# PSUM operands for the small VectorE operations of a block with a scan and a gated expert layer

### Which function is being tuned?

```python
mod = (_silu(c) @ wmod).reshape(4, 6, 1, -1)                 # sa, ca, ga, sb, cb, gb
h = _layernorm(x) * (1 + ca) + sa                            # norm 1
# state-space layer: complex diagonal recurrence over the 1024 tokens
Bu = einsum('bld,nd->bln', h, b_bar);  h_t = h_{t-1} * a_bar + Bu_t
y = einsum('bln,dn->bld', hs, C).real + D * h
x = x + ga * (_layernorm(h + y) * gamma + beta)              # norm 2
h = _layernorm(x) * (1 + cb) + sb                            # norm 3
# expert layer: the best of 8 experts by logit, weighted with its softmax score
logits = h @ Wg + bg;  e = argmax(softmax(logits))
x = x + gb * ((silu(h @ W1[e] + b1[e]) @ W2[e] + b2[e]) * score[e])
```

### Which lines change?

PSUM bank 7, which held the ranks, becomes a scratch bank that VectorE alone writes and reads once the set-up is over. In round 1 VectorE copies the decay column, the gate's constants, the reset pattern and the rank weights of the experts into it. The scans of sequences 1 to 3 read the decay from there, the gate reads and writes its logits and its best value there. The statistics behind bn_stats are summed in another form: one reduction over both halves, two identical scalar_tensor_tensor (half the sum minus one mean, which is half the difference of the two means), of which one goes to PSUM for norm 3 and for norm 1 of the last sequence, and their product. The ranks are counted into spare columns of the gate's bank 5; as each sequence now uses the same columns, TensorE waits with the gate product of sequence g until the rank product of sequence g-1 is read (`rank_read`), and that read is moved ahead of the rest of the rank work (`own_rank`).

```diff
+        rank_at = banks[5][:, CNT:CNT + TPG * NE]
+        own = banks[7]
+        ps_sums1 = own[:, 0:16].rearrange("p (k t) -> p k t", t=TPG)
+        ps_half1 = own[:, 16:24]
+        ps_sums3 = own[:, 24:40].rearrange("p (k t) -> p k t", t=TPG)
+        ps_half3 = own[:, 40:48]
+        ps_decay = own[:, 48:49]
+        ps_iota_r = own[:, 56:64]
+        ps_lgt = own[:, 64:128].rearrange("p (t e) -> p t e", e=NE)
+        ps_best = own[:, 128:136]
+        ps_cst = own[:, 136:168].rearrange("p (g e) -> p g e", e=NE)
+        ps_reset = own[:, 168:240].rearrange("p (e t) -> p e t", t=TPG + 1)
...
             def gate(g):
+                if g >= 1:
+                    pe.wait_ge(rank_read, g)
...
-                q = lambda k: six[:, g % 2, :, k]
-                m = lambda k: small[:, g % 2, k, :]
-                step(V.tensor_tensor(m(0), q(1), q(4), ALU.add))
-                step(V.tensor_tensor(m(1), q(1), q(4), ALU.subtract))
-                step(V.tensor_tensor(m(2), q(2), q(5), ALU.add))
-                after(n[0] - 1)
-                step(V.tensor_tensor(m(3), m(1), m(1), ALU.mult))
+                step(V.tensor_reduce(sums, six.rearrange("p t (h v) -> p v t h", v=3)[:, 1:3, :, :], AX_X, ALU.add))
+                after()
+                for d in (half, small[:, 0, :]):
+                    step(V.scalar_tensor_tensor(d, sums[:, 0, :], 0.5, six[:, :, 4], ALU.mult, ALU.subtract))
+                after()
+                step(V.tensor_tensor(small[:, 1, :], half, small[:, 0, :], ALU.mult))
                 after()
-                V.scalar_tensor_tensor(m(4), m(2), 4.0 / DM, m(3), ALU.mult, ALU.add).then_inc(what, 1)
+                V.scalar_tensor_tensor(small[:, 4, :], sums[:, 1, :], 1.0 / DM, small[:, 1, :], ALU.mult, ALU.add
+                                       ).then_inc(what, 1)
...
-                    V.tensor_tensor_scan(state[:, s], col(RR).broadcast_to([P, HALF]), drive[:, s], init,
+                    decay = col(RR) if g == 0 else ps_decay
+                    V.tensor_tensor_scan(state[:, s], decay.broadcast_to([P, HALF]), drive[:, s], init,
...
-                V.tensor_tensor(lg, hg[:, g % 2, :, DM:GW], cst[:, g, :].unsqueeze(1).broadcast_to([P, TPG, NE]),
+                V.tensor_tensor(lg, hg[:, g % 2, :, DM:GW], ps_cst[:, g, :].unsqueeze(1).broadcast_to([P, TPG, NE]),
...
-                                     iota_r[:, :].unsqueeze(1).broadcast_to([P, TPG, NE]), ALU.mult))
+                                     ps_iota_r.unsqueeze(1).broadcast_to([P, TPG, NE]), ALU.mult))
...
+            def own_rank(g):
+                dve.wait_ge(rank_ps, g + 1)
+                V.tensor_tensor(rk[:, :, :], rank_at.rearrange("p (t e) -> p t e", e=NE),
+                                oh[:, g, :, 1:TPG + 1].rearrange("p e t -> p t e"), ALU.mult).then_inc(rank_read, 1)
...
+            def scratch():
+                dve.wait_ge(modb_copied, NG + 1)
+                dve.wait_ge(cst_ready, 1)
+                step(V.tensor_copy(ps_decay, col(RR)))
+                step(V.tensor_copy(ps_cst, cst[:, :, :]))
+                step(V.tensor_copy(ps_reset, reset[:, :, :]))
+                after()
...
             for r in ROUNDS[1:]:
+                if r == 1:
+                    scratch()
...
+                if r == 1:
+                    step(V.tensor_copy(ps_iota_r, iota_r[:, :]))
...
+                if there(r - 2) and r <= NG:
+                    own_rank(r - 2)
                 if there(r - 2) and r < NG:
                     ranks(r - 2)
```

More of the change, by code:

```diff
@@ L185, in adaln_block @@
         hg = sb("hg", [P, 2, TPG, GW])
-        lgt = sb("lgt", [P, TT, NE])
         lmx = sb("lmx", [P, TT])
         lwk = sb("lwk", [P, TPG, NE])
-        lbest = sb("lbest", [P, TPG])
         oh = sb("oh", [P, NG, NE, TPG + 1], BF16)
@@ L264, in adaln_block @@
         lgt_ready, oh_ready, rank_ps = sem("lgt_ready"), sem("oh_ready"), sem("rank_ps")
+        rank_read = sem("rank_read")
         lsh_ready, OB_ready = sem("lsh_ready"), sem("OB_ready")
@@ L281, in adaln_block @@
         hg_bank = lambda g, k: banks[(5, 6, 2, 3)[k]] if g == NG - 1 else banks[5 + k % 2]
-        rank_bank = banks[7]
         ROUNDS = range(-1, NG + 2)
@@ L303, in adaln_block @@
         row_bank = (5, 6, 7, 5, 1)
+        CNT = 2 * GW
+        rank_at = banks[5][:, CNT:CNT + TPG * NE]
+        count_at = banks[5][:, CNT + TPG * NE:CNT + TPG * NE + NE]
+        own = banks[7]
[9 more added lines that the diff above has]
+        ps_reset = own[:, 168:240].rearrange("p (e t) -> p e t", t=TPG + 1)
         block = ctx.enter_context(nc.Block())
@@ L525, in std_1 @@
                 act.wait_ge(stats1, g + 1)
-                nc.scalar.activation(sm[:, g % 2, 5, :], sm[:, g % 2, 4, :], ACT.Sqrt, bias=eps[:, :],
-                                     scale=0.25).then_inc(std1, 1)
+                nc.scalar.activation(sm[:, g % 2, 5, :], sm[:, g % 2, 4, :], ACT.Sqrt, bias=eps[:, :]
+                                     ).then_inc(std1, 1)
             def norm1(g):
@@ L576, in gate3 @@
                 act.wait_ge(stats3, g + 1)
-                nc.scalar.activation(sm3[:, g % 2, 5, :], sm3[:, g % 2, 4, :], ACT.Sqrt, bias=eps[:, :],
-                                     scale=0.25).then_inc(std3, 1)
+                nc.scalar.activation(sm3[:, g % 2, 5, :], sm3[:, g % 2, 4, :], ACT.Sqrt, bias=eps[:, :]
+                                     ).then_inc(std3, 1)
             def exponentials(g):
@@ L792, in count @@
                 pe.wait_ge(oh_ready, g + 1)
-                w = TPG * NE
-                nc.tensor.matmul(rank_bank[:, g * w:(g + 1) * w], upper[:, :],
+                nc.tensor.matmul(rank_at, upper[:, :],
                                  oh[:, g, :, 1:TPG + 1].rearrange("p e t -> p t e"), start=True, stop=False)
-                i = nc.tensor.matmul(rank_bank[:, g * w:(g + 1) * w], ones_b[:, :],
+                i = nc.tensor.matmul(rank_at, ones_b[:, :],
                                      ohsum[:, g, :, 0:TPG].rearrange("p e t -> p t e"), start=False, stop=True)
                 if g == NG - 1:
-                    i = nc.tensor.matmul(rank_bank[:, NG * w:NG * w + NE], ones_b[:, :],
+                    i = nc.tensor.matmul(count_at, ones_b[:, :],
                                          ohsum[:, g, :, TPG], start=True, stop=True)
@@ L946, in _, with stats, sums1 @@
             step(V.memset(reset[:, :, 0:1], 0.0))
-            def stats(g, s_in, six, small, what):
+            def stats(s_in, six, sums, half, small, what):
                 for t in range(TPG):
-                    step(V.bn_stats(six[:, g % 2, t, :], s_in(t)))
+                    step(V.bn_stats(six[:, t, :], s_in(t)))
                 after()
-                q = lambda k: six[:, g % 2, :, k]
-                m = lambda k: small[:, g % 2, k, :]
-                step(V.tensor_tensor(m(0), q(1), q(4), ALU.add))
-                step(V.tensor_tensor(m(1), q(1), q(4), ALU.subtract))
-                step(V.tensor_tensor(m(2), q(2), q(5), ALU.add))
-                after(n[0] - 1)
-                step(V.tensor_tensor(m(3), m(1), m(1), ALU.mult))
-                after()
-                V.scalar_tensor_tensor(m(4), m(2), 4.0 / DM, m(3), ALU.mult, ALU.add).then_inc(what, 1)
+                step(V.tensor_reduce(sums, six.rearrange("p t (h v) -> p v t h", v=3)[:, 1:3, :, :], AX_X, ALU.add))
+                after()
+                for d in (half, small[:, 0, :]):
[5 more added lines that the diff above has]
+                                       ).then_inc(what, 1)
+            def sums1(g):
+                return ps_sums1 if g == NG - 1 else sm[:, g % 2, 8:10, :]
             def ln1(g):
@@ L966, in ln1 @@
                     dve.wait_ge(xn_ready, 2 * (g - 1))
-                stats(g, lambda t: x[:, g * TPG + t, :], st, sm, stats1)
+                stats(lambda t: x[:, g * TPG + t, :], st[:, g % 2, :, :], sums1(g),
+                      ps_half1 if g == NG - 1 else sm[:, g % 2, 10, :], sm[:, g % 2, :, :], stats1)
             def ln1_end(g):
@@ L972, in ln1_end @@
                 after()
-                V.scalar_tensor_tensor(sm[:, g % 2, 7, :], sm[:, g % 2, 0, :], -0.5, sm[:, g % 2, 6, :],
+                V.scalar_tensor_tensor(sm[:, g % 2, 7, :], sums1(g)[:, 0, :], -0.5, sm[:, g % 2, 6, :],
                                        ALU.mult, ALU.mult).then_inc(rstd1, 1)
@@ L1129, in ln3 @@
                     dve.wait_ge(hg_ready, TPG * (g - 1))
-                stats(g, lambda t: pay[:, g * TPG + t, DM:2 * DM], st3, sm3, stats3)
+                stats(lambda t: pay[:, g * TPG + t, DM:2 * DM], st3[:, g % 2, :, :], ps_sums3, ps_half3, sm3[:, g % 2, :, :], stats3)
             def ln3_end(g):
@@ L1140, in choose @@
                 ts = slice(g * TPG, (g + 1) * TPG)
-                lg, bc = lgt[:, ts, :], lambda t: t.unsqueeze(2).broadcast_to([P, TPG, NE])
```

(24 more changed lines are left out.)

### What does the profiler show before the change?

One profiled execution on the slowest core, in us unless ns is written; L12 is line 12 of the kernel. 1 busy time (PEld: TensorE's weight loads), 2 busy tenths in 40 slices (PEclk: granted clock), 3 DMA queues, 4 the chain that ended last, 5 costly groups with the idle time before them and its releaser, 6 DMA issues.

```text
span 237.1 us, 4194 instructions
## 1 busy us (share of the span) xinstructions
PE 166.8 (70%) x1059; PEld 137.1 (58%) x1060; DVE 147.0 (62%) x462; ACT 126.0 (53%) x392; POOL 138.8 (59%) x140
## 2 busy tenths in 40 slices
PE   0918499768566675660123999999999999989910
PEld 0505187257255454550122999998998888878810
DVE  3698992895999999789950244454544454444310
ACT  3494467863962554759500656566565555545500
POOL 6980264854757425714007577777777777777730
PEclk9999958797999689777555799999999999999975
DMA  4699700000039700321974523324333333334100
GB/s 124 158 313 336 226 0 1 0 3 0 1 90 164 105 0 1 110 69 66 297 173 115 151 76 112 96 84 107 102 98 89 91 110 96 89 104 108 33 4 0
DMA packets 23095, 23.13 MB, mean 98 GB/s; under 512 B 2960, under 2 KB 19526, under 8 KB 23080
## 3 DMA queue, kind: packets, MB, share of 16 engines
q1 hardware_dynamic: 19104, 12.77, 21.6%
q0 software_dynamic: 3744, 9.79, 14.8%
q10 hardware_dynamic: 232, 0.40, 0.6%
HBM read 14.54 MB, written 8.86 MB: 99 GB/s over the span
## 4 chain that ended last, share of the span: by engine, by line
DVE 26%; PE 25%; POOL 15%; issue 13%; DMA 7%; ACT 3%; POOLq 0%; DVEq 0%; SPq 0%; ACTq 0%
PE bank L892 7%; PE bank L876 7%; DVE state L1109 4%; POOL out_x L491 4%; POOL hg L486 4%; POOL hT L486 4%; DMA rows<-pay 3%; DVE st L951 3%; DVE OB L1190 3%; PE bank L755 2%; PE bank L757 2%; DVE drive L1104 2%; DMA hT<-rows,gidx_i 2%; DMA hg<-rows,gidx_i 1%; DVE gated L1122 1%
## 5 line engine op out<-in xcount | busy, mean ns | idle before, releaser
L673 ACT ACTIVATE xn<-bank,gated 128x128 f32<-128x128 f32 x156 | 44.6, 368 | 28.4 <-PE bank L876 28.4
L491 POOL DMA_INDIRECT out_x<-gated,sidx_i x39 | 40.1, 1027 | 14.4 <-issue 11.9
L892 PE MATMUL bank<-W2s,xn 128*128 x312 | 45.2, 288 | 0.0
L876 PE MATMUL bank<-gated 128*128 128x128 f32 x312 | 44.2, 287 | 0.0
L1299 DVE COPY gated<-W1s 128x516 f32 x39 | 19.3, 494 | 34.0 <-PE bank L876 20.5
L876 PEld LDWEIGHTS bank<-gated 128*128 128x128 f32 x312 | 39.5, 199 | 0.9 <-issue 0.4
L892 PEld LDWEIGHTS bank<-W2s,xn 128*128 128x128 f32 x312 | 37.7, 191 | 2.6
L486 POOL DMA_INDIRECT hg<-rows,gidx_i x20 | 19.9, 994 | 20.7 <-DMA rows<-pay 14.9
L420 POOL TENSOR_TENSOR tabs<-state,tabs 128x512 f32<-128x512 f32 x8 | 10.4, 1300 | 24.0 <-DVE state L1109 14.1
L666 ACT COPY gated<-bank 128x128 f32<-128x128 f32 x39 | 10.4, 267 | 23.9 <-PE bank L868 23.1
L486 POOL DMA_INDIRECT hT<-rows,gidx_i x19 | 18.8, 987 | 5.8 <-issue 5.2
(11 more groups left out here) (227 smaller groups left out, 316.1 us busy)
## 6 DMA issues: line engine op xcount, KB each, us to landing
rows<-pay SPq DMA_DIRECT2D x4, 1028.0 KB, 6.4
x<-in_L_attn_u SPq DMA_DIRECT2D x4, 512.0 KB, 5.4
W1s<-in_L_ffn_W SPq DMA_DIRECT2D x8, 256.0 KB, 6.2
W2s<-in_L_ffn_W SPq DMA_DIRECT2D x8, 256.0 KB, 6.0
rows<-modb SPq DMA_DIRECT2D x4, 512.0 KB, 9.9
out_x<-gated,sidx_i POOLq DMA_INDIRECT x39, 2.3
wm<-in_L_wmod ACTq DMA_DIRECT2D x1, 384.0 KB, 3.9
hg<-rows,gidx_i POOLq DMA_INDIRECT x20, 3.1
```

Source lines behind the costliest of these rows:

```text
L491: nc.gpsimd.indirect_dma_start(out_rows, bass.IndirectOffsetOnAxis(ap=sidx_i[:, j:j + 1], axis=0), outb[j % 4], None, bounds_check=NTOK - ...
L673: i = nc.scalar.activation(hid[j.mod2][:, k, :], banks[2 + j.mod2][:, k * P:(k + 1) * P], ACT.Silu, bias=w1t[j.mod2][:, DH + k:DH + k + 1])
L876: i = nc.tensor.matmul(banks[2 + j.mod2][:, k * P:(k + 1) * P], w1t[j.mod2][:, k * P:(k + 1) * P], hTt[j.mod2][:, :], start=True, stop=True)
L892: i = nc.tensor.matmul(banks[6 + j.mod2][:, 0:DM], hid[j.mod2][:, k, :], W2s[:, bass.ds(e, 1), k, :].rearrange("p o d -> p (o d)"), start= ...
```

### What were the times without the change?

| | |
|---|---|
| median of 3 runs | 236.97 us (236.36 to 236.99) |
| span of the profiled execution | 237.1 us |
| busy: TensorE, VectorE, ScalarE, GpSimd | 166.8, 147.0, 126.0, 138.8 us |
| VectorE busy in 44 to 63, 63 to 82, 82 to 98, 98 to 118 us | 16.29, 18.38, 15.27, 17.81 us |
| GpSimd busy in the same stretches | 10.82, 12.22, 6.91, 6.02 us |
| share of the chain that ended last: VectorE, TensorE, GpSimd | 26%, 25%, 15% |
| L955, L956, L957 (sums of 8 elements), shortest and longest of 8 | 171 and 1983, 156 and 1303, 156 and 2378 ns |
| last row stores issued, first gather | 117.30, 124.34 us |

### What was expected?

The prediction took VectorE, busy 67.8 of 74 us from 44 to 118 us, to carry most of the chain. Stretching removed less copies, longer statistics and handed-on waits, 12 - 0.6 - 1.0 - 2.3, gave about 8 us: 229.0 us, range 226.0 to 233.5.

### What happened to the run time?

Faster: a run takes 3.8% less time than it did.

| | before | after |
|---|---|---|
| median | 236.98 us (236.36 to 239.03, 4 runs) | 228.25 us (226.76 to 229.20, 4 runs) |
| after over before | | 0.9616, 95% interval 0.9549 to 0.9683 |
| span of the profiled execution | 237.1 us | 224.9 us |
| reciprocal of norm 1 of sequence 2 (last step before the rounds) | 43.12 us | 41.06 us |
| last row stores issued | 117.30 us | 106.45 us |

The kernel became 8.7 us faster.

What follows compares the result with a forecast made beforehand.

Steps and rivals of the forecast that it cites:

- this mechanism: On VectorE in the rounds: two-SBUF-operand operations stand still during GpSimd's long tensor_tensor, those with a PSUM operand do not.
- operations with two SBUF operands: VectorE operations said to wait for GpSimd: two small sums 1.23 and 2.30 us against 0.16, scans 2.14 against 1.28.
- The sum of the stretching: Waits on the VectorE chain that the new operands take away, in scans, norm sums and gate: together about 12 us.
- 6.5 in the norms: Stretching of the small norm sums on the chain, said to go away: 0.8, 3.9 and 1.8 us.
- 5.7 in scans and gate: Stretching on the chain said to go away: scans 1.5 and 0.8 us, gate operations 0.7, 1.0 and 1.7 us.
- What is handed on: Eight f16 comparisons behind the ranks, reached earlier, meet GpSimd's work in rounds 2 and 3: 2.3 us taken back.
- copies and longer sums: Added VectorE work: three or four copies into the bank, about 0.6 us; longer statistics, about 0.2 us in five calls.
- The wait of the last gate product: Last gate product waits for the rank read, costing some tenths, while the last comparisons escape GpSimd.
- The part behind the rounds: Everything behind 118 us, the row stores, gathers and expert tiles, should only move forward.

Runs made afterwards that it cites:

- run 32: Not a label but a count: the kernel before, unchanged, executed 32 more times beside the follow-up kernels; medians 236.96 us (19 times) and 236.93 us (13 times).

### Why the time fell, and where the forecast of its parts missed

**The cause.** The kernel fell from 236.98 to 228.25 us, mainly because small VectorE operations and scans no longer stand still while GpSimd runs a long tensor_tensor. With the same instructions and the scratch area in SBUF instead of PSUM the kernel took 237.41 us, so without the operands' place nothing of the gain is left. With GpSimd's residual sum cut to 8 of 128 channels in the kernel before, and VectorE's list unchanged, it took 232.94 us, so GpSimd is what VectorE stood still for. Nor is PSUM quicker by itself: with GpSimd idle the scan took 1.22 to 1.23 us with its decay in SBUF too. The forecast of 229.0 us rested on this mechanism, and the total held.

**A part that came through TensorE's clock.** In the two profiled executions the rounds (the scans, norms and choices of experts of sequences 1 to 3, ahead of the row stores) shrank by 8.8 us, from 74.18 to 65.39. Of these, 1.3 us come through TensorE's clock: its readout of sequence 1 ran at 1.2 GHz before (granted clock 0.50, 0.43 us a step) and at 2.4 GHz after (1.00, 0.22 us a step). The forecast had no term for it. What the change did to VectorE in the rounds is 7.5 us, where the forecast summed to 8.1. Of the eight kernels profiled, only the kernel before and the one with just the new form of the sums had the low clock there; in both, and in no other, the first scan of sequence 1 had stood still until it took 2.73 us and TensorE had then paused for 2.2 us ahead of the readout's second half. So the low clock may itself follow from the stalled scan, but no run varied it on its own, and that is not shown. Either way the forecast did not foresee it, and this part of the agreement is luck.

The Trainium skill states the rule for the operands in "SBUF — State Buffer", section "Who interferes with whom": an instruction with two SBUF inputs contends with a GpSimd instruction that reads SBUF, one with at most one SBUF input outside the two-port modes does not. The traces agree: with a PSUM decay the scans take 1223 ns beside GpSimd, with an SBUF one up to 2731 ns; the statistics of 128 elements (one SBUF input) take 278 ns everywhere.

**Which operations stand still.** The forecast named operations with two SBUF operands, and the f16 comparisons. That was too narrow. In after a tensor_scalar over 8 float32 elements, from SBUF to SBUF with one tensor as source, took 0.80 us beside the shift (a GpSimd product in two halves of 1.25 us) and 2.27 us beside the residual (a GpSimd sum of 2.34 us), against 0.17 us alone; a copy from SBUF to SBUF took 2.33 us beside the residual and 0.18 us when its target was PSUM. The Trainium skill, "SBUF — State Buffer", section "Who interferes with whom", counts copy and tensor_scalar among those that can enter a two-port mode and so contend when their operands meet its conditions, and says that whichever of the two issues first holds the shared ports for its whole instruction while the other fully blocks. The trace agrees: the two rank operations of after end 0.03 us behind the GpSimd operation that each met.

**The sum of the stretching.** Forecast: about 12 us in all, 6.5 in the norms and 5.7 in scans and gate. Measured in the rounds: 9.3 us between the whole scratch area in SBUF and in PSUM, of which, with TensorE's clock set aside, scans and gate carry 7.1 to 7.6 and the norms 1.7 to 2.2. (The forecast set the stretched scans beside 1.28 us, which is the time of the second half's scan; undisturbed, the first half's takes 1.22.) Scans and gate came out above their 5.7 us for two reasons. The forecast looked at VectorE's waits alone, and GpSimd waits as well: in the kernel before, its cast of 128 elements behind the join started inside a scan and took 1.21 us on the chain, and 0.28 us in after, where that scan has its decay in PSUM. That is 0.9 us. And a part is a cost of the comparison: the SBUF version has a copy that stood still for 2.25 us on the chain, in place of a scan that lost 1.5 us in the kernel before, 0.7 us more. Without these two, scans and gate stand at 5.5 to 6.0 us, close to the forecast.

**What is handed on.** The step that failed is what the forecast took back, 2.3 us, for waits handed on to eight f16 comparisons behind the ranks, which it expected to meet GpSimd's work in rounds 2 and 3 once the sums in front of them were freed. The place was wrong: in rounds 2 and 3 those took 1.39 us for eight, as before. The wait fell on two operations between the sums and the comparisons, in the rank arithmetic, and there it came to 0.63 + 2.10 us in round 2 and 0.63 us in round 3 (0.80 and 2.27 against 0.17 us), 3.4 us. Behind the gate a copy of 8 bf16 elements took another 0.4 and 0.3 us (0.59 and 0.51 against 0.18 us). This makes the norm sums worth little: with them back in SBUF the kernel took 229.41 us, which its interval does not set apart from 228.25, because the residual then cost 2.26 us in the sums and not 2.27 us behind them. So the norm term of 6.5 us was over-sized by 4 to 5 us; less the whole 2.3 us taken back it is still too large by 2 to 2.5. Scans and gate and the clock made up for it, and the total came out right with parts that did not.

**The costs.** Forecast: 1.6 us for copies and longer sums. The trace of the changed kernel bears out both terms: the three copies of round 1 put 0.4 us on the chain (42.02 to 42.43 us) and the fourth 0.1, and the arithmetic behind the statistics took 0.88 us where GpSimd did not meet it, against 0.65 before, 0.2 us in each of five calls. The whole times are too coarse for it: with the scratch area in SBUF the kernel took 0.5 us (medians) to 1.8 us (ratio) more than before, and the new form of the sums alone gave 1.0052 with an interval that holds 1.

**The wait of the last gate product and the tail.** Forecast: some tenths lost to the rank read, something won as the last comparisons escape GpSimd. Both happened, and they go together. The last gate product starts behind the rank read; the comparisons took 1.39 us where they had taken 3.46. With the rank read moved forward the product started 1.8 us sooner after the third choice of experts, the comparisons took 3.46 us again, and the kernel stayed at 228.40 us. From the last norm-3 statistics to the row stores it is 14.5 us before and 14.7 after: the tail gained nothing.

**The part behind the rounds.** Forecast: it only moves forward. From the first gather to the end it took 112.8 us before and 112.7 us after.

**What stays open.** The profiled execution of after was already 2.1 us ahead when the rounds began. In the set-up a small VectorE product (modr times gam_r, 4 partitions of 128 elements, at 26.91 us in both) took 1.23 us in the kernel before, where GpSimd's first product started at 26.68, and 0.28 us in after, where it started at 27.16. Of the eight profiled executions five took 0.28 us there and reached the rounds at 41.1 to 41.5 us, with a granted TensorE clock of 0.80 to 0.83 in 30 to 44 us; three took 1.23 to 1.33 us and reached them at 42.6 to 43.2, with a clock of 0.74 to 0.76. The kernel with the area in SBUF is among the three though its set-up is that of after. So one set-up can go either way, and whether the change alters how often was not measured. The kernel before, run 32 more times, fell into two groups, ten executions of 233.5 to 234.8 us and 22 of 235.8 to 238.9 us; its four compared executions, from 236.36 us up, belong with the second. Its fastest is still 4 us above the slowest of the changed kernel (229.20 us). Whether the two groups are the two set-ups was not measured, and neither was what moved TensorE's clock in the rounds.

### What carries over to other kernels?

A VectorE instruction of 8 elements that takes one or two microseconds is no slow instruction: look at what GpSimd runs at that moment, and compare the line with itself when GpSimd is idle. One operand in PSUM frees an operation with two tensor sources, a PSUM target freed a copy; but the next copy, tensor_scalar or two-source operation in the list that lies wholly in SBUF inherits the wait, so an operand moved in the middle of a chain of small operations brings little unless the chain behind it up to GpSimd's pause is free as well. Here it paid in the long scans and the gate steps, with little of the kind behind them. And before a difference of a microsecond is put down to such a change, compare TensorE's granted clock in the same stretch of both profiles: it was worth 1.3 us here.

### What did the runs show of the hardware that was not expected?

- A tensor_scalar or a copy, with one tensor source, stands still too if source and target lie in SBUF: tensor_scalar over 8 float32 elements 2.27 us against 0.17, copy of 32 elements 2.33 us against 0.18 into PSUM. The reductions and the statistics instruction, also with one source in SBUF, were not stretched: groups of 197 to 228 ns and 278 ns, the same in all kernels.
- The wait goes both ways. GpSimd's joins, shifts and residuals keep their 1.2 to 1.3 us (512 elements) and 2.33 to 2.36 us (1024) while VectorE waits for them; but a GpSimd cast of 128 elements that started at 63.16 us, inside a scan of 62.65 to 64.30 us with its decay in SBUF, took 1.21 us and ended at 64.37. With the decay in PSUM it took 0.28 us.
- A sequence of GpSimd operations can stop one VectorE operation after another: beside shift and residual, three following sums of 8 elements took 0.91, 1.23 and 2.30 us in the kernel before; with the short residual the third took 0.35 us beside a GpSimd operation of 0.32.
